# Moving the routing one-hots of GpSimd in a fused decoder layer: behind rstd, and into the next iteration

## The chip, the cores and the metric

The kernel runs on one core of a Trainium2 chip. The metric is the device time of one execution in microseconds (us). Five engines take part: TensorE (PE in the profile, its weight loads PEld), VectorE (DVE), ScalarE (ACT), GpSimd (POOL), and SyncE (SP), which here issues nearly all DMAs. They run their own instruction streams in order and meet at semaphores.

## The reference, cut to what matters

```python
x = _layernorm(x + _L0_attn_ref(x, ...))                    # windowed self attention, 4 heads
x = _layernorm(x + _L0_xattn_ref(x, ctx_1024, ctx_1024, ...))   # cross attention, 16 heads
x = _layernorm(x + _L0_ffn_ref(x, ...))                     # top-2 of 8 experts

def _L0_ffn_ref(x, Ws, bs, Wg, Wu, Wd):
    xt = x.reshape(-1, d)
    logits = xt @ Ws + bs
    topk_w, topk_idx = jax.lax.top_k(logits, 2)
    topk_w = jax.nn.softmax(topk_w, axis=-1)
    combine = jnp.sum(one_hot(topk_idx, 8) * topk_w[..., None], axis=1)
    g, u = einsum("td,edf->tef", xt, Wg), einsum("td,edf->tef", xt, Wu)
    y = einsum("tef,efd->ted", silu(g) * u, Wd)
    return einsum("ted,te->td", y, combine).reshape(b, n, d)
```

x is 16 batches of 100 tokens of 256 numbers, the context 16 batches of 361 rows. All is float32. The kernel computes the expert part for chosen tokens alone. So it sorts the 3200 pairs of token and expert into 32 tiles of 128 rows, and the list of rows is built on the chip while the cross attention still runs.

## The kernel before, in words

Three stages follow one another: self attention (8 pairs of batches, until about 105 us of the span), cross attention (one loop over batches, until about 400 us), and the experts (32 tiles, until the end). The change touches the cross attention alone.

**The loop of the cross attention.** Its variable `i` runs from -1 to 16. The order on every engine is written out by hand. In one iteration TensorE takes 16 heads, `h` = 0 to 15: for each head the query scores of batch `i + 1` (`query_scores`, L1610) and the transposed key scores of batch `i` (`key_scores`, L1621), and between the heads pieces of other work. VectorE takes the maximum over each row of query scores (L2167), ScalarE the exponential of the key scores (L1937). The maxima must be subtracted before the exponential. They go in through the matmul itself, as bfloat16 rows: GpSimd splits eight heads' maxima into three bfloat16 parts (`split_maximum`, four instructions, L1419 to L1426), TensorE turns them (`turn_maximum`, L1651), and ScalarE writes them into the tile of keys and queries (L1942). There are two halves of heads. `split_maximum(i, 1)` stands first in GpSimd's iteration and TensorE wants it at head 4; `split_maximum(i + 1, 0)` stands in the middle, and TensorE wants it at head 12.

**Keys and queries in parts.** Keys and queries of batch `i + 2` are split into three bfloat16 parts: VectorE's first part (L2174) and rest (L2179), ScalarE's second part (L1961), VectorE's third part (L2184), and GpSimd's `copy_first`, two copies (L1431, L1432) of the first part to other places. This is done for two halves. `copy_first(i + 2, 0)` waits for the VectorE cast at head 2, `copy_first(i + 2, 1)` for the one at head 7. SyncE then stacks the parts by DMA; TensorE uses them one iteration later.

**The tail of a batch.** For batch `i - 1` GpSimd adds a constant to the residual (`x1b`, L1471) and, after VectorE's moments at head 10 (L2206), computes `rstd` (`cve` L1492, `crstd` L1494); VectorE then writes x2 at head 13.

**The routing.** The sixteen batches are routed in five groups: batches 0 to 3, 4 to 7, 8 to 11, 12 to 14, and 15. `GROUP_AT = {6: 0, 10: 1, 14: 2}` tells at which iteration a group's logits are ranked. One iteration later, at 7 and 11, VectorE computes each pair's place in the lists and splits it into tile and lane (`split`, at head 5, semaphore `split_ok`, L355 and L356). For each batch and each of its two choices, `hot(k)` then makes a pair of one-hot matrices: `vt` (L364, which tile) and `ln` (L365, which lane, times the token's number). That is 8 values of `k` for a group of four batches. Groups 0 and 1 are done on GpSimd, groups 2 and 3 on VectorE. TensorE multiplies the eight pairs (`enter_group`, L371) at head 12 of iterations 8 and 12, just ahead of `turn_maximum(i + 1, 0)`.

The ring of one-hots has 8 places, so a group fills it whole.

Of the kernel before, what the change touches and what calls it, by code (L numbers as in the profile page):

```python
# [17 lines left out]
NB, L, D = 16, 100, 256  # L18
# [51 lines left out]
GROUPS = ((0, 4), (4, 8), (8, 12), (12, 15), (15, 16))  # L70
RK = slice(L + E, L + E + 4 * E)
LS = slice(RK.stop, RK.stop + P)
GROUP_AT = {c1 + 2: g for g, (_, c1) in enumerate(GROUPS[:3])}
# [1028 lines left out]
def attention(nc, until_experts, ps, ident, x, xT, wqT, wqkvT, bqk, bqkv, wop, w2T, b2, cross, cross_sources, x1d, x1Td, ctxT,  # L1102
# [3 lines left out]
    with ExitStack() as ctx:  # L1106
# [133 lines left out]
        def stages(i):  # L1240

            return 0 <= i + 2 < NB, 0 <= i + 1 < NB, 0 <= i < NB, 0 <= i - 1 < NB
# [3 lines left out]
        with nc.Block() as block:  # L1246
# [121 lines left out]
            def _(pool):  # L1368
# [46 lines left out]
                def split_maximum(b, half):  # L1415

                    pool.wait_ge(max_ok, H * b + HH * (half + 1))
                    wait(pool, mT_mm[half], b)
                    pool.tensor_copy(part(half, 0), mx[:, half, :]).then_inc(mxp_step[half], 1)  # L1419
                    pool.wait_ge(mxp_step[half], 3 * b + 1)  # L1420
                    pool.tensor_tensor(mxr[:, half, :], mx[:, half, :], part(half, 0),
                                       ALU.subtract).then_inc(mxp_step[half], 1)
                    pool.wait_ge(mxp_step[half], 3 * b + 2)
                    pool.tensor_copy(part(half, 1), mxr[:, half, :]).then_inc(mxp_step[half], 1)
                    pool.wait_ge(mxp_step[half], 3 * b + 3)
                    pool.tensor_tensor(part(half, 2), mxr[:, half, :], part(half, 1),  # L1426
                                       ALU.subtract).then_inc(mxp_ok[half], 1)

                def copy_first(b, m):
                    pool.wait_ge(k1_ok, 2 * b + m + 1)  # L1430
                    pool.tensor_copy(parts[:, m, 0:3:2, 0:CTX], parts[:, m, 4:5, 0:CTX].to_broadcast([P, 2, CTX]))  # L1431
                    pool.tensor_copy(parts[:, m, 3:6:2, CTX:KQ],  # L1432
                                     parts[:, m, 4:5, CTX:KQ].to_broadcast([P, 2, L])).then_inc(hi_ok, 1)
# [18 lines left out]
                for i in ITER[1:]:  # L1452
                    kq, s, t, tail = stages(i)
                    if t:
                        split_maximum(i, 1)
                    if i == NB - 1:
                        pool.wait_ge(R.cw_out, 16 * 2)
                    if i - 1 in GROUP_AT:
                        R.weights(pool, GROUP_AT[i - 1])
                    if i in GROUP_AT:  # L1460
                        R.below(pool, GROUP_AT[i])
                    if kq:
                        copy_first(i + 2, 0)
                    if i == 13:
                        R.join(pool)
                    if i == NB:
                        R.below(pool, 3)
                    if tail:
                        pool.wait_ge(x1_in, 16 * i)
                        pool.wait_ge(c_ok, 1)  # L1470
                        pool.tensor_tensor(x1b[:, :], x1b[:, :], cbc[:, :], ALU.add).then_inc(x1b_ok, 1)  # L1471
                    if i == NB - 1:
                        for u in range(2):
                            pool.wait_ge(kq_in[u], 16 * SLOTS * NB)
                        pool.wait_ge(t_mm, H * (NB - 1))
                        pool.wait_ge(v_mm, 2 * NB)
                        pool.wait_ge(R.x2_out, 32 * GROUPS[1][1])
                        pool.wait_ge(R.full_ok, 8)
                        for u in range(3):
                            X.gather(pool, Step(0, u), GROUPS[1][1] * L)  # L1480
                    if i < NB - 1 and i - 1 in GROUP_AT:
                        g = GROUP_AT[i - 1]
                        pool.wait_ge(R.split_ok, 2 * g + 2)
                        for k in range(2 * GROUPS[g][0], 2 * GROUPS[g][0] + 4):
                            R.hot(pool, k)
                    if kq:
                        copy_first(i + 2, 1)
                    if s:
                        split_maximum(i + 1, 0)
                    if tail:  # L1490
                        pool.wait_ge(mv_ok, i)
                        pool.tensor_scalar(ve[:, :], mv[:, 1:2], EPS, None, ALU.add).then_inc(ve_ok, 1)  # L1492
                        pool.wait_ge(ve_ok, i)
                        pool.tensor_tensor(rstd[:, :], ve[:, :], mhalf[:, :], ALU.pow).then_inc(rstd_ok, 1)  # L1494
                    if i in GROUP_AT:
                        R.kept(pool, GROUP_AT[i])
                    if i < NB - 1 and i - 1 in GROUP_AT:
                        g = GROUP_AT[i - 1]
                        for k in range(2 * GROUPS[g][0] + 4, 2 * GROUPS[g][1]):
                            R.hot(pool, k)  # L1500
                    if i == 3:
                        R.late_constants(pool)
                    if i == NB - 1:
                        X.constants(pool)
                        X.gather(pool, Step(0, 3), GROUPS[1][1] * L)
                    if i == NB:
                        R.kept(pool, 3)
                        R.weights(pool, 3)
# [941 lines left out]
```

## Time and profile before

| | |
|---|---|
| median of 3 timed runs | 663.36 us (662.55 to 664.28) |
| span of the profiled execution, first to last instruction | 659.8 us |
| the median less that span | 3.56 us |
| TensorE busy (PE) in the span | 623.2 us, 94% |
| VectorE, ScalarE, GpSimd busy | 57%, 48%, 44% |
| mean granted TensorE clock | 0.978 |
| share of PE in the chain that ended last | 82% |

The profile is of one execution, and no time of it is recorded beside its span. The span is a little shorter than the timed runs, which also hold what lies before the first and behind the last instruction. An engine that is busy for 94% of a span leaves 6% of waiting, and the list of TensorE's waits says behind whom. In the timelines each row is an instruction, or several alike, with its start, its duration, its engine and line, and in brackets the idle time of the engine ahead of it and who ended that.

### The profile page before, as it was taken

How to read it: one execution, taken by the hardware profiler on the slowest of the kernel's cores; microseconds unless marked ns; L12 is line 12 of the kernel's file. 1: busy time of each engine (PE TensorE's matmuls, PEld its weight loads, DVE VectorE, ACT ScalarE, POOL GpSimd, SP SyncE). 2: the span in 40 equal slices, each digit the busy share in tenths (PEclk: the TensorE clock that was granted, in tenths of full speed). 3: DMA queues.
4: the chain of work that ended last, by engine and by line, in shares of the span. 5: the costliest groups of instructions: out<-in, count | busy, mean ns of one | idle time of the engine just before them, and what ended most of it. 6: DMA issues, size and time to landing. Idle time of an engine off the chain costs nothing.

```text
span 659.8 us, 16890 instructions
## 1 busy us (share of the span) xinstructions
PE 623.2 (94%) x5909; PEld 531.4 (81%) x5910; DVE 375.0 (57%) x997; ACT 314.6 (48%) x813; POOL 292.8 (44%) x526
## 2 busy tenths in 40 slices
PE   7999978999999998999899979999999999999994
PEld 6999955677777776777677768899999999999994
DVE  3778786777777876788677857322222222222245
ACT  2455452777777766777667675121121222112124
POOL 4345465333463349444764252424343342425244
PEclk9999995999999999999989999999999999999998
DMA  8332204565666654444343348688676777666543
GB/s 245 109 93 75 64 28 128 161 195 179 203 191 193 191 136 127 111 127 116 104 109 103 91 143 292 227 271 224 203 212 225 234 231 218 211 196 204 180 138 140
DMA packets 73298, 109.37 MB, mean 166 GB/s; under 512 B 9802, under 2 KB 50834, under 8 KB 72466
## 3 DMA queue, kind: packets, MB, share of 16 engines
q1 hardware_dynamic: 67282, 100.40, 48.9%
q0 software_dynamic: 5952, 8.14, 5.5%
q8 instruction: 38, 0.62, 0.4%
q14 instruction: 26, 0.21, 0.1%
HBM read 73.77 MB, written 12.44 MB: 131 GB/s over the span
## 4 chain that ended last, share of the span: by engine, by line
PE 82%; DVE 7%; POOL 3%; issue 3%; ACT 2%; DMA 1%; SPq 0%; POOLq 0%; DVEq 0%; ACTq 0%
PE ps L804 22%; PE ps L853 11%; PE ps L1610 6%; PE ps L1662 6%; PE ps L1684 6%; PE ps L1637 5%; PE ps L1621 5%; PE ps L1542 3%; PE ps L1705 2%; PE ps L1670 2%; PE ps L1550 2%; PE ps L1531 2%; PE ps L1587 1%; POOL r_ln L365 1%; PE ps L784 1%
## 5 line engine op out<-in xcount | busy, mean ns | idle before, releaser
L2167 DVE TENSOR_REDUCE cmx<-ps 100x1 f32<-100x361 f32 x256 | 134.6, 531 | 61.1 <-PE ps L1610 56.7
L804 PE MATMUL ps<-xsT,W 128*128 128x128 f32 x1408 | 164.5, 275 | 0.0
L804 PEld LDWEIGHTS ps<-xsT,W 128*128 128x128 f32 x1408 | 160.6, 192 | 0.3 <-issue 0.2
L1937 ACT ACTIVATE cpr<-ps 128x300 f32<-128x300 f32 x256 | 104.7, 419 | 58.6 <-PE ps L1621 58.0
L1610 PE MATMUL ps<-st 96*100 96x361 bf16 x256 | 85.7, 338 | 4.7 <-DVE cmx L2167 3.4
L1621 PEld LDWEIGHTS ps<-st 120*128 120x128 bf16 x768 | 62.6, 102 | 32.6 <-issue 9.2
L853 PE MATMUL ps<-WD,hT 128*128 x384 | 88.1, 379 | 0.5 <-issue 0.5
L1621 PE MATMUL ps<-st 120*128 120x100 bf16 x768 | 76.6, 208 | 4.3 <-ACT st L1942 2.0
L853 PEld LDWEIGHTS ps<-WD,hT 128*128 128x128 f32 x384 | 70.6, 190 | 8.9 <-issue 0.5
L1008 DVE TENSOR_SCALAR y<-ps,wt 128x256 f32<-128x256 f32 x28 | 13.6, 484 | 106.3 <-PE ps L853 106.3
L719 POOL DMA_INDIRECT accd<-y,si x28 | 44.9, 1605 | 64.6 <-DMA accd<-y,si 54.5
L885 ACT ACTIVATE sg<-ps 128x512 f32<-128x512 f32 x32 | 19.1, 596 | 95.2 <-PE ps L804 81.5
L1431 POOL COPY parts<-parts 128x722 bf16<-128x722 bf16 x32 | 27.9, 873 | 67.9 <-DVE parts L2174 67.9
L1684 PE MATMUL ps<-cwv_sb,cx 128*128 128x256 f32 x192 | 53.2, 400 | 0.0
L1610 PEld LDWEIGHTS ps<-st 96*100 96x100 bf16 x256 | 32.5, 127 | 23.8 <-DVE cmx L2167 13.8
L1662 PE MATMUL ps<-cx,cwk_sb 128*128 128x361 f32 x128 | 47.6, 495 | 0.0
L1637 PE MATMUL ps<-cpr,cva 128*32 128x100 f32 (+1 forms) x1536 | 47.0, 255 | 0.0
L700 POOL DMA_INDIRECT xs<-x2d,gi x32 | 32.7, 1023 | 25.7 <-POOL gi L697 25.7
L993 DVE TENSOR_TENSOR hT<-sg,ps 128x128 f32<-128x128 f32 x32 | 9.2, 288 | 52.8 <-ACT sg L888 52.8
L877 ACT ACTIVATE wt<-xs 128x8 f32<-128x8 f32 x32 | 6.7, 209 | 63.5 <-PE ps L784 61.9
L1637 PEld LDWEIGHTS ps<-cpr,cva 128*32 128x32 f32 (+1 forms) x1536 | 32.7, 110 | 5.1
L1684 PEld LDWEIGHTS ps<-cwv_sb,cx 128*128 128x128 f32 x192 | 33.4, 193 | 2.6
(270 smaller groups left out, 1033.8 us busy)
## 6 DMA issues: line engine op xcount, KB each, us to landing
W<-in_wgu SPq DMA_DIRECT2D x32, 1408.0 KB, 6.5
st<-parts SPq DMA_DIRECT2D x192, 115.2 KB, 2.5
WD<-in_wd SPq DMA_DIRECT2D x6, 1024.0 KB, 5.5
cx<-in_ctxT SPq DMA_DIRECT2D x16, 361.0 KB, 4.1
x_sb<-in_x SPq DMA_DIRECT2D x8, 200.0 KB
x1d<-x SPq DMA_DIRECT2D x8, 200.0 KB
x1Td<-x1T SPq DMA_DIRECT2D x8, 200.0 KB, 3.5
x1T_sb<-x1Td SPq DMA_DIRECT2D x16, 100.0 KB, 3.7
```

What stands on the lines that cost most here:

```text
L700: pool.indirect_dma_start(self.xs[:, t.slot, :], None, self.x2d[0:known, :], bass.IndirectOffsetOnAxis(ap=self.gi[:, t.slot:t.slot + 1], a ...
L719: pool.indirect_dma_start(self.accd, bass.IndirectOffsetOnAxis(ap=self.si[:, t.par:t.par + 1], axis=0), self.y[:, t.par, :], None, compute ...
L804: mm = pe.matmul(out[:, i * P:(i + 1) * P], self.columns(t, k, c), self.xsT[:, t.par, k, :], start=(k == 0), stop=(k == KC - 1))
L853: mm = pe.matmul(ps[:, bank, 0:D], hT[:, t.par, c, :], WD[:, c, bass.ds(e, 1), :], start=(c == 0), stop=(c == FC - 1))
L1431: pool.tensor_copy(parts[:, m, 0:3:2, 0:CTX], parts[:, m, 4:5, 0:CTX].to_broadcast([P, 2, CTX]))
L1610: pe.matmul(ps[0:L, B_S + h % 2, 0:CTX], st[b % NX][0:SR, h, CTX:KQ], st[b % NX][0:SR, h, 0:CTX], start=True, stop=True).then_inc(s_mm, 1)
L1621: mm = pe.matmul(ps[:, B_T + h % 2, c * L:(c + 1) * L], st[b % NX][:, h, FROM[c]:FROM[c] + P], st[b % NX][:, h, CTX:KQ], start=True, stop= ...
L1637: mm = pe.matmul(ps[j * VC:(j + 1) * VC, B_O, g * L:(g + 1) * L], va[b % 2][0:n, c, h, :], pr[0:n, h % (2 * HG), c * L:(c + 1) * L], start ...
L1662: mm = pe.matmul(ps[:, M0 + m, 0:CTX], wk_sb[:, k, m * P:(m + 1) * P], cx[b % NX][:, k, :], start=(k == 0), stop=(k == KC - 1))
L1684: mm = pe.matmul(ps[:, bank, o:o + D], cx[b % NX][:, k, FROM[c]:FROM[c] + P], wv_sb[:, k, :], start=(k == 0), stop=(k == KC - 1))
L1937: act.activation(pr[:, h % (2 * HG), :], ps[:, B_T + h % 2, 0:NCH * L], ACT.Exp).then_inc(exp_ok, 1)
L2167: dve.tensor_reduce(mx[:, half, hh:hh + 1], ps[0:L, B_S + h % 2, 0:CTX], AX_X, ALU.max).then_inc(max_ok, 1)
```

## The change

GpSimd's order within the loop changes, for groups 0 and 1. No other engine's stream changes, and no instruction is added or removed.

```diff
-                    if i < NB - 1 and i - 1 in GROUP_AT:
-                        g = GROUP_AT[i - 1]
-                        pool.wait_ge(R.split_ok, 2 * g + 2)
-                        for k in range(2 * GROUPS[g][0], 2 * GROUPS[g][0] + 4):
+                    if i < NB - 1 and i - 2 in GROUP_AT:
+                        g = GROUP_AT[i - 2]
+                        for k in range(2 * GROUPS[g][0] + 4, 2 * GROUPS[g][1]):
                             R.hot(pool, k)
                     if kq:
                         copy_first(i + 2, 1)
...
                         R.kept(pool, GROUP_AT[i])
                     if i < NB - 1 and i - 1 in GROUP_AT:
                         g = GROUP_AT[i - 1]
-                        for k in range(2 * GROUPS[g][0] + 4, 2 * GROUPS[g][1]):
+                        pool.wait_ge(R.split_ok, 2 * g + 2)
+                        for k in range(2 * GROUPS[g][0], 2 * GROUPS[g][0] + 4):
                             R.hot(pool, k)
```

Between the two places stand `copy_first(i + 2, 1)`, `split_maximum(i + 1, 0)` and `rstd`. The condition `i - 1 in GROUP_AT` is met by a group at iteration 7 and 11, `i - 2 in GROUP_AT` at 8 and 12. The call of `kept` is for iterations 6, 10 and 14 and so is never in one iteration with these one-hots. The lines behind the first place move up by one: `cve` is L1491 and `crstd` L1493 in the kernel after.

GpSimd in iteration 7, before. The first two rows are the last of the first four one-hot pairs, then come `copy_first(9, 1)`, `split_maximum(8, 0)` and `rstd`, and the last two rows are the first of the other four pairs. In brackets stand the semaphores that an instruction waits for.

```order
L364 TENSOR_SCALAR r_vt<-r_tiles,r_vb 100x104
L365 TENSOR_SCALAR r_ln<-r_lanes,r_lane,r_tok 100x128
L1431 COPY parts<-parts 128x2x361 [waits c_k1_ok]
L1432 COPY parts<-parts 128x2x100
L1419 CAST mxp<-cmx 100x8 [waits mT_mm0,c_max_ok]
L1421 TENSOR_TENSOR mxr<-cmx,mxp 100x8 [waits mxp_step0]
L1424 CAST mxp<-mxr 100x8 [waits mxp_step0]
L1426 TENSOR_TENSOR mxp<-mxr,mxp 100x8 [waits mxp_step0]
L1492 TENSOR_SCALAR cve<-cmv 100x1 [waits c_mv_ok]
L1494 TENSOR_TENSOR crstd<-cve,mhalf2 100x1 [waits c_ve_ok]
L364 TENSOR_SCALAR r_vt<-r_tiles,r_vb 100x104
L365 TENSOR_SCALAR r_ln<-r_lanes,r_lane,r_tok 100x128
```

The same place after. The first row follows straight on `x1b`, and the last two rows are the first of the first four pairs.

```order
L1431 COPY parts<-parts 128x2x361 [waits c_k1_ok]
L1432 COPY parts<-parts 128x2x100
L1419 CAST mxp<-cmx 100x8 [waits mT_mm0,c_max_ok]
L1421 TENSOR_TENSOR mxr<-cmx,mxp 100x8 [waits mxp_step0]
L1424 CAST mxp<-mxr 100x8 [waits mxp_step0]
L1426 TENSOR_TENSOR mxp<-mxr,mxp 100x8 [waits mxp_step0]
L1491 TENSOR_SCALAR cve<-cmv 100x1 [waits c_mv_ok]
L1493 TENSOR_TENSOR crstd<-cve,mhalf2 100x1 [waits c_ve_ok]
L364 TENSOR_SCALAR r_vt<-r_tiles,r_vb 100x104 [waits r_split_ok]
L365 TENSOR_SCALAR r_ln<-r_lanes,r_lane,r_tok 100x128
```

Ahead of the split of the maxima there are four pairs fewer in iteration 7; behind `rstd` there are four pairs in both.

GpSimd in iteration 8, before: `x1b`, `copy_first(10, 1)` and `split_maximum(9, 0)`.

```order
L1471 TENSOR_TENSOR x1b<-x1b,cbc 100x256 [waits c_c_ok,c_x1_in]
L1431 COPY parts<-parts 128x2x361 [waits c_k1_ok]
L1432 COPY parts<-parts 128x2x100
L1419 CAST mxp<-cmx 100x8 [waits mT_mm0,c_max_ok]
L1421 TENSOR_TENSOR mxr<-cmx,mxp 100x8 [waits mxp_step0]
L1424 CAST mxp<-mxr 100x8 [waits mxp_step0]
L1426 TENSOR_TENSOR mxp<-mxr,mxp 100x8 [waits mxp_step0]
```

The same place after; the first two rows are the last of the group's eight pairs, and three more pairs and `x1b` stand ahead of them.

```order
L364 TENSOR_SCALAR r_vt<-r_tiles,r_vb 100x104
L365 TENSOR_SCALAR r_ln<-r_lanes,r_lane,r_tok 100x128
L1431 COPY parts<-parts 128x2x361 [waits c_k1_ok]
L1432 COPY parts<-parts 128x2x100
L1419 CAST mxp<-cmx 100x8 [waits mT_mm0,c_max_ok]
L1421 TENSOR_TENSOR mxr<-cmx,mxp 100x8 [waits mxp_step0]
L1424 CAST mxp<-mxr 100x8 [waits mxp_step0]
L1426 TENSOR_TENSOR mxp<-mxr,mxp 100x8 [waits mxp_step0]
```

Four pairs now stand ahead of this copy and of the split of the maxima of batch 9. Iterations 11 and 12 change in the same way.

## Rows read from the trace of the kernel before

**Rows 1.** The page: busy time of PE, and the granted clock in 40 slices.
```profile
PE 623.2 (94%) x5909; PEld 531.4 (81%) x5910; DVE 375.0 (57%) x997; ACT 314.6 (48%) x813; POOL 292.8 (44%) x526
...
PEclk9999995999999999999989999999999999999998
```

**Rows 2.** Waits of PE over the span: total, times, longest (us).
```profile
PE ps L1651 <- POOL mxp L1426: 4.4, 2, 2.2
...
PE ps L1699 <- DVE at L2193: 3.0, 5, 0.9
```

**Rows 3.** Timeline of PE, iterations 7 and 11: start, us, engine, line [idle before].
```profile
253.86 0.48 PE L1723 MATMUL ps<-ws_sb,x2T 128*100 128x8 f32 x4
256.55 0.26 PE L1651 MATMUL ps<-negid,mxp 100*120 100x100 bf16 x1 [2.21 <-POOL mxp L1426]
...
329.67 0.26 PE L1651 MATMUL ps<-negid,mxp 100*120 100x100 bf16 x1 [2.21 <-POOL mxp L1426]
```

**Rows 4.** Timeline of POOL, iteration 7 and the start of iteration 8.
```profile
246.79 0.56 POOL L364 TENSOR_SCALAR r_vt<-r_tiles,r_vb 100x104 f16<-100x104 f16 x1 [0.99 <-DVE r_lane L356]
...
248.13 1.62 POOL L364 TENSOR_SCALAR r_vt<-r_tiles,r_vb 100x104 f16<-100x104 f16 x1
...
254.47 0.78 POOL L1431 COPY parts<-parts 128x722 bf16<-128x722 bf16 x1
...
256.30 0.20 POOL L1426 TENSOR_TENSOR mxp<-mxr,mxp 100x8 bf16<-100x8 f32 x1
...
257.35 0.63 POOL L364 TENSOR_SCALAR r_vt<-r_tiles,r_vb 100x104 f16<-100x104 f16 x1
...
261.86 0.79 POOL L365 TENSOR_SCALAR r_ln<-r_lanes,r_lane,r_tok 100x128 f16<-100x128 f16 x1
...
263.48 0.91 POOL L1426 TENSOR_TENSOR mxp<-mxr,mxp 100x8 bf16<-100x8 f32 x1
```

**Rows 5.** Timeline of POOL in iterations without one-hots.
```profile
213.44 0.79 POOL L1431 COPY parts<-parts 128x722 bf16<-128x722 bf16 x1 [3.35 <-DVE parts L2174]
...
215.68 0.20 POOL L1426 TENSOR_TENSOR mxp<-mxr,mxp 100x8 bf16<-100x8 f32 x1
217.02 0.22 POOL L1492 TENSOR_SCALAR cve<-cmv 100x1 f32<-100x1 f32 x1 [1.14 <-DVE cmv L2206]
217.32 1.32 POOL L1494 TENSOR_TENSOR crstd<-cve,mhalf 100x1 f32<-100x1 f32 x1
...
280.98 0.79 POOL L1431 COPY parts<-parts 128x722 bf16<-128x722 bf16 x1 [3.15 <-DVE parts L2174]
...
282.44 0.72 POOL L1471 TENSOR_TENSOR x1b<-x1b,cbc 100x256 f32<-100x256 f32 x1
```

**Rows 6.** Timeline of DVE, iterations 7 and 8.
```profile
249.04 0.39 DVE L2174 CAST parts<-kf 128x461 bf16<-128x461 f32 x1
...
252.38 0.18 DVE L2206 BATCH_NORM_AGGREGATE cmv<-cstats 100x2 f32<-100x6 f32 x1
...
262.68 0.41 DVE L2174 CAST parts<-kf 128x461 bf16<-128x461 f32 x1
...
267.15 0.71 DVE L2184 TENSOR_TENSOR parts<-rf,parts 128x361 bf16<-128x361 f32 x2
...
272.75 0.70 DVE L2184 TENSOR_TENSOR parts<-rf,parts 128x361 bf16<-128x361 f32 x2
```

**Rows 7.** Timeline of PE, the next uses of the maxima, iterations 8 and 12.
```profile
265.20 0.21 PE L1651 MATMUL ps<-negid,mxp 100*120 100x100 bf16 x1
...
274.26 0.21 PE L1651 MATMUL ps<-negid,mxp 100*120 100x100 bf16 x1
...
339.37 0.21 PE L1651 MATMUL ps<-negid,mxp 100*120 100x100 bf16 x1
```

**Rows 8.** Windows of 1 us: busy PE, PEld, DVE, ACT, POOL, granted clock, DMA.
```profile
257.00:258.00 1.00, 1.00 (x31) 0.77 (x29) 0.86 (x2) 0.84 (x2) 1.00 (x3) 1.00 0.71 184
...
331.00:332.00 1.00, 1.00 (x17) 0.56 (x8) 0.12 (x1) 0.71 (x2) 1.00 (x3) 0.50 0.64 182
```

## The prediction, made before the kernel after had run

> **What bounds the kernel now.** I read the page first. TensorE is busy for 94% of the span [rows 1], so a change pays only where TensorE stands still. The list of its waits is next, and it has one entry that belongs to the changed code: `turn_maximum` (L1651) waited for GpSimd's split of the maxima (L1426) 2 times, 4.4 us in all [rows 2]. Then I looked up where these two waits are. They are at 256.55 and 329.67 us, each 2.21 us long [rows 3], which is head 12 of iterations 7 and 11, the iterations in which GpSimd makes one-hots. Third is GpSimd's timeline there [rows 4]. It starts the four pairs at 246.79, as soon as the split of the places is there. They end at 254.47. Only then come the two copies and the split of the maxima, which ends at 256.50, and TensorE goes on at 256.55. GpSimd has no idle time in this chain, so what it does there is paid in full beyond 254.34, when TensorE had finished its logits (253.86 + 0.48, [rows 3]).
>
> **Iteration 7, what is removed.** With the four pairs gone from there, the copy waits for VectorE's cast, which ends at 249.43 (249.04 + 0.39, [rows 6]). From the start of the copy to the end of the split an iteration without one-hots takes 215.88 - 213.44 = 2.44 us [rows 5]. So the maxima are ready at about 249.5 + 2.44 = 251.9, which is 2.4 us ahead of 254.34. The wait of 2.21 us goes whole. What stands next there is `query_scores` of the same head and then the usual chain; in the iterations without one-hots the trace shows no TensorE wait at this place, as the list has only the two [rows 2].
>
> **Iteration 7, what moves behind rstd.** VectorE's moments end at 252.56 (252.38 + 0.18, [rows 6]). From the start of `cve` to the end of `crstd` it takes 218.64 - 217.02 = 1.62 us [rows 5], so GpSimd begins the first four pairs at about 254.2. The wait for `split_ok` costs nothing there, since it was met at about 246.7 before the old first pair [rows 4]. Before, the other four pairs stood here and began at 257.35. They took 262.65 - 257.35 = 5.30 us [rows 4]. That gives 259.5 now. Behind them is `split_maximum(8, 1)`, until 264.39 before, 1.74 us behind the last pair, one of its four instructions having taken 0.91 us [rows 4]. So it ends at 261.3 at the latest by these rows, 0.4 us behind the cast for which the next copy waits. TensorE wants it at 265.20 - 2.21 = 262.99 [rows 3, 7]. It is hidden, with 1.7 us of room.
>
> **Iteration 8, what is added.** TensorE wants the next half of maxima at 274.26 - 2.21 = 272.05 [rows 3, 7]. The first cast of VectorE ends at 263.09 - 2.21 = 260.88 [rows 3, 6]. GpSimd's two copies and `x1b` take 283.16 - 280.98 = 2.18 us [rows 5], so four pairs begin at about 263.1. How long they take has two ends in the rows. Undisturbed it is 5.30 us, and next to VectorE's part work, as in iteration 7 before, it is 254.47 - 246.79 = 7.68 us [rows 4]. The reason is seen in the second `vt`: 1.62 us against 0.56 for the first [rows 4].
> - At 5.30: the pairs end at 268.4, copies and split 2.44 later at 270.9. No wait is left.
> - At 7.68: the pairs end at 270.8. The copies and split then take 256.50 - 254.47 = 2.03 us [rows 4], since the cast has long been done, and end at 272.8. TensorE waits about 0.8 us.
>
> I take the second. VectorE's two-instruction L2184 stands at 267.15 and 272.75 before [rows 6], so at 264.94 and 270.54 now, in the way of the pairs or the copy just as in iteration 7. The wait left is 0.8 us, and if GpSimd comes to the first copy only at 261.3, the 0.4 us make it 1.2. The one-hots themselves are wanted a little earlier by `enter_group`, just ahead of `turn_maximum`. They are there by 270.8 and do not decide.
>
> The Trainium skill says why the moved pairs should meet the same trouble. "SBUF — State Buffer", section "SBUF: two separate sides", says that VectorE and GpSimd share a port pair as an exclusive lock, that a VectorE instruction with two SBUF inputs or in a two-port mode takes it for its whole length, and that the loser waits. By that rule the place in the iteration counts: a pair moved to where VectorE adds and casts the parts pays for it again. The 1.62 us of that `vt`, with L2184 at work on VectorE, agrees.
>
> **The rest of what moves.** No DMA is issued by the moved instructions. SyncE waits for `copy_first(i + 2, 1)` before it stacks the parts. That copy ends 4 us earlier in iteration 7, and in iteration 8 about 3 us later than it did relative to TensorE; the stack is used only at head 8 of the next iteration, some 12 us on. I cost it at nothing. `crstd` in iteration 8 comes about 0.9 us behind the maxima, as before in iteration 7, where the wait at L1651 was the only one.
>
> **The sum.** Per group 2.21 - 0.8 = 1.4 us, for two groups 2.8 us. Iteration 12 is taken to be like 8.
>
> **The clock.** Behind the second of the two waits TensorE's granted clock is 0.50, the 1.2 GHz level, in the window from 331; behind the first it stays at 1.00, which is 2.4 GHz [rows 8]. The way from there to the next L1651 is 339.37 - 329.67 = 9.70 us against 265.20 - 256.55 = 8.65 us [rows 3, 7], so this fall cost 1.05 us. It came behind a wait of 2.21 us. The 40 slices of 16.5 us show a lower clock only in the seventh, the 21st and the last [rows 1], which leaves none behind most of the five waits of up to 0.9 us at L1699 [rows 2]. With waits of 0.8 us I expect none. Against the profiled execution the sum is then 659.8 - 2.8 - 1.05 = 655.9 us of span, and with the 3.56 us between span and median 659.5. But one wait of two was followed by a fall, and I don't know in how many of the timed runs it was. So I take half of it, 0.5 us, off the median: 663.36 - 2.8 - 0.5 = 660.0 us.
>
> The Trainium skill, "TensorE: Matmul & The Clock Gate", section "HAM oscillation — how this bites in real kernels", says that a matmul engine that pauses for data falls back to the low level and does the next work cold. The fall behind the second wait agrees, the first wait does not.
>
> **Rivals.**
> 1. *Forecast*: the wait shrinks to about 0.8 us and moves one iteration on. 660.0 us, own range 659.2 to 661.3. Chance 0.58.
> 2. *All hidden*: the pairs in iteration 8 take nearer to 5.3 us, or the copies slip between VectorE's instructions. For it: one pair of L364 and L365 is 1.3 us undisturbed, and there is 1.1 us of room then. Against it: L2184 twice in the way. 663.36 - 4.42 - 0.5 = 658.4 us. Chance 0.20.
> 3. *The wait moves whole*: the same pairs, copies and split stand ahead of the same `turn_maximum`, only one iteration later, and the profile would show 2.2 us at iterations 8 and 12. For it: the queue is the same. Against it: in iteration 7 the pairs had to wait for `split_ok` until 246.79, 0.99 us [rows 4], and now they don't; `enter_group` and the undelayed VectorE add a few tenths more. GpSimd would have to be 1.4 us later than I have it. 663.4 us, no change. Chance 0.16.
> 4. *Slower, GpSimd's debt adds up*: the first four pairs behind `rstd` take 7.68 us too, from 254.2 to 261.9. The split of the other half follows until 263.7, and TensorE waits 0.7 us at head 4 of iteration 8. The copy and `x1b` then end at 265.9, the other pairs at 273.6, the split at 275.6. TensorE, ready at 272.05 + 0.7, waits 2.9 us. That is 3.6 us against 2.21, so 1.4 us lost per group: 663.36 + 2.8 = 666.2 us. It turns the sign from the point at which the first four pairs take 1.1 us more than 5.30, as 0.8 + 0.4 + 1.1 is the old wait. The 5.30 us were measured behind this very `rstd`, which speaks against it. Chance 0.06.
>
> **How the numbers follow.** What a measurement of this kernel can tell from no change is about 0.3%, 2.0 us, so 661.4 and 665.3 are the bounds. Case 2 and most of case 1 are faster, 0.20 + 0.54 = 0.74. Case 3 and the rest of case 1 are within, 0.20. Case 4 is slower, 0.06. The range is from 658.2 (case 2, with the fall of the clock saved almost whole) to 662.3 (a wait of 1.7 us left per group): what is left out is most of case 3, case 4 and a little of case 2, 2 in 10.
>
> **What would show it.** In the profile after, the L1651 rows of iterations 7 and 11 have no idle time; those at head 12 of iterations 8 and 12 have 0.5 to 1.2 us behind L1426; the one at head 4 of 8 and 12 has none. GpSimd's last four pairs begin about 2.2 us behind the first cast's end, and take about 7 us. The granted clock has no 0.50 window near 330. I am wrong in the size if the pairs in iteration 8 take under 6 us or over 8.5, and in the cause if iteration 7 still waits at L1651.

## The result, and the profile after

| | before | after |
|---|---|---|
| timed runs | 662.95 us median of 4 (661.51 to 664.28) | 656.90 us median of 4 (655.57 to 657.65) |
| ratio after to before, 95% interval | | 0.9904 (0.9882 to 0.9925) |
| span of the profiled execution | 659.8 us | 655.7 us |
| mean granted TensorE clock | 0.978 | 0.984 |

The change makes the kernel about 6 us faster. The forecast was 660.0 us with a range from 658.2 to 662.3, so the sign was right and the size was not: it had 3.4 us. A ratio is as recorded with its interval, and need not be the quotient of the two medians; where they tell different amounts, both are given. The two profiled spans differ by 4.1 us alone, because the profiled execution after lost 1.9 us before the loop reached iteration 7 (L1651 at head 4 of iteration 7 stands at 245.60 before and 247.51 after), where the kernels are the same. In the four runs of after, and in 56 of 64 runs of before, the time lies 1.9 to 2.1 us above the run's own span. So the 3.56 us ahead of the prediction probably set the median of before against the span of a faster execution. The forecast was taken off the median and does not hang on it.

The page of after, busy times and the granted clock in 40 slices, to be held against [rows 1]:

```profile
PE 623.2 (95%) x5909; PEld 531.7 (81%) x5910; DVE 373.1 (57%) x997; ACT 314.9 (48%) x813; POOL 292.5 (45%) x526
...
PEclk9999996899999999999999999999999999999998
```

TensorE does the same 623.2 us of work. The dip of the clock in the 21st slice is gone; the one in the seventh and eighth lies at the end of self attention and the first heads of the cross attention, from 98 us on, as before. TensorE stands still there too, for 2.0 and 2.4 us in both kernels (96 to 101 us, L1577).

TensorE's waits over the span of after (total, times, longest):

```profile
PE ps L1577 <- ACT a_pr L1920: 4.6, 3, 2.4
PE ps L1610 <- DVE cmx L2167: 4.6, 6, 2.6
PE ps L1699 <- DVE at L2193: 3.0, 5, 0.9
```

The entry of L1651 behind GpSimd's L1426, 4.4 us in [rows 2], is gone from the list. The timeline of TensorE in iterations 7 and 8 of after:

```profile
256.11 0.23 PE L1651 MATMUL ps<-negid,mxp 100*120 100x100 bf16 x1
...
273.35 0.63 PE L371 MATMUL ps<-r_ln,r_vt 100*104 100x128 f16 x8
273.93 0.26 PE L1651 MATMUL ps<-negid,mxp 100*120 100x100 bf16 x1
```

The row at 256.11 has no idle time, where [rows 3] has 2.21 us. And the timeline of GpSimd:

```profile
251.41 1.57 POOL L1431 COPY parts<-parts 128x722 bf16<-128x722 bf16 x1 [3.70 <-DVE parts L2174]
...
254.02 0.20 POOL L1426 TENSOR_TENSOR mxp<-mxr,mxp 100x8 bf16<-100x8 f32 x1
...
256.20 0.56 POOL L364 TENSOR_SCALAR r_vt<-r_tiles,r_vb 100x104 f16<-100x104 f16 x1
...
260.67 0.79 POOL L365 TENSOR_SCALAR r_ln<-r_lanes,r_lane,r_tok 100x128 f16<-100x128 f16 x1
...
262.23 0.45 POOL L1426 TENSOR_TENSOR mxp<-mxr,mxp 100x8 bf16<-100x8 f32 x1
...
264.86 0.55 POOL L364 TENSOR_SCALAR r_vt<-r_tiles,r_vb 100x104 f16<-100x104 f16 x1
...
266.71 1.29 POOL L365 TENSOR_SCALAR r_ln<-r_lanes,r_lane,r_tok 100x128 f16<-100x128 f16 x1
...
268.64 1.28 POOL L365 TENSOR_SCALAR r_ln<-r_lanes,r_lane,r_tok 100x128 f16<-100x128 f16 x1
...
270.43 0.79 POOL L365 TENSOR_SCALAR r_ln<-r_lanes,r_lane,r_tok 100x128 f16<-100x128 f16 x1
271.17 0.79 POOL L1431 COPY parts<-parts 128x722 bf16<-128x722 bf16 x1
...
272.20 0.85 POOL L1419 CAST mxp<-cmx 100x8 bf16<-100x8 f32 x1
...
273.68 0.20 POOL L1426 TENSOR_TENSOR mxp<-mxr,mxp 100x8 bf16<-100x8 f32 x1
```

The maxima of iteration 7 are ready at 254.22, 1.9 us ahead of TensorE. The four pairs behind `rstd` take 5.22 us (256.20 to 261.42), against 5.30 in [rows 4]. Those in iteration 8 take 6.31 us (264.86 to 271.17), and the maxima come at 273.88, when TensorE has just finished the list matmuls.

**Where the time came from.** The starts of L1651 are a ruler: there are two in each iteration, and the way from one to the next shows what each half iteration costs TensorE. In us, from the timelines of the profiled executions:

| way to L1651 at | before | after | difference |
|---|---|---|---|
| iteration 7, head 12 | 10.95 | 8.60 | -2.35 |
| iteration 8, head 4 | 8.65 | 8.64 | -0.01 |
| iteration 8, head 12 | 9.06 | 9.18 | +0.12 |
| iteration 9, head 4 | 8.77 | 8.82 | +0.05 |
| iteration 11, head 12 | 10.95 | 8.59 | -2.36 |
| iteration 12, head 4 | 9.70 | 8.63 | -1.07 |
| iteration 12, head 12 | 9.09 | 9.38 | +0.29 |
| iteration 13, head 4 | 8.86 | 8.88 | +0.02 |

The sum is -5.31 us: 4.71 from the two waits and their neighbourhood, 1.07 from the fall of the clock, and 0.47 given back in the other rows. (A fall is a stretch in which the granted clock is at 0.50.) Before, the way with the wait in it was followed by a fall of the clock in one case of two. What the experiments had to settle is how much the clock is worth on average, since the timed difference is 6 us, and why so little was given back in iterations 8 and 12.

### The profile page after: what moved, and what is told of

The parts are those of the page before. It is cut to its first block, busy times and chain, and to the rows that moved or that the text cites. A ratio compares the mean times of both kernels' runs of the same rounds, so it can differ in the third digit from the quotient of the medians.

```text
span 655.7 us, 16890 instructions
## 1 busy us (share of the span) xinstructions
PE 623.2 (95%) x5909; PEld 531.7 (81%) x5910; DVE 373.1 (57%) x997; ACT 314.9 (48%) x813; POOL 292.5 (45%) x526
## 4 chain that ended last, share of the span: by engine, by line
PE 82%; DVE 8%; POOL 3%; issue 3%; ACT 2%; DMA 1%; POOLq 0%; SPq 0%; DVEq 0%; ACTq 0%
PE ps L804 23%; PE ps L853 12%; PE ps L1610 6%; PE ps L1684 6%; PE ps L1662 6%; PE ps L1637 5%; PE ps L1621 5%; PE ps L1542 3%; PE ps L1705 2%; PE ps L1531 2%; PE ps L1550 2%; PE ps L1670 2%; PE ps L1587 1%; DVE cmx L2167 1%; PE ps L784 1%
## 5 line engine op out<-in xcount | busy, mean ns | idle before, releaser
L1431 POOL COPY parts<-parts 128x722 bf16<-128x722 bf16 x32 | 29.5, 923 | 68.8 <-DVE parts L2174 68.8
```

## The experiments

In all of them the ruler above is read beside the time. Where the pairs are placed by a plan, the two places of the loop read

```diff
+                    for at, g, lo, hi in AHEAD:      # ahead of copy_first(i + 2, 1); BEHIND: behind rstd and kept
+                        if i == at:
+                            if lo == 0:
+                                pool.wait_ge(R.split_ok, 2 * g + 2)
+                            for k in range(2 * GROUPS[g][0] + lo, 2 * GROUPS[g][0] + hi):
+                                R.hot(pool, k)
```

and the entries are (iteration, group, first pair, last pair + 1). These kernels have a few lines more, so L364 and L1426 of GpSimd are L366 and L1428 in them, and L1651 of TensorE is L1656.

### One group at a time

```diff
+AHEAD = ((8, 0, 4, 8), (11, 1, 0, 4))     # g0_only: group 0 new, group 1 old
+BEHIND = ((7, 0, 0, 4), (11, 1, 4, 8))
```

> Only group 0 (iterations 7 and 8) has the new order, group 1 the old. Theory A, the waits alone: the L1651 wait of iteration 7 is gone, that of iteration 11 stays at 2.2 us; the way from L1651 at head 4 of iteration 7 to the one at head 12 of iteration 9 (45.7 us before, 43.5 after) shortens by 2.2 us, and the time falls by about 2.2 us, to a ratio of 0.9967. Theory B, the clock rides on the wait of iteration 11: the same, and the fall to 1.2 GHz behind 329 us is still seen in the profile. Rival C, the two groups are not independent (what is late in one is made up by slack elsewhere): less than 1 us.

Measured: 659.30 us median of 11 against 662.36 of 28, ratio 0.9937 (0.9914 to 0.9961), so 3.1 us by the medians and 4.2 us (2.6 to 5.7) by the ratio: more than the 2.2 us of the wait alone. The way that the expectation names is 43.80 us in this run, and 46.02 us before, not 45.7.

```diff
+AHEAD = ((7, 0, 0, 4), (12, 1, 4, 8))     # g1_only: group 0 old, group 1 new
+BEHIND = ((7, 0, 4, 8), (11, 1, 0, 4))
```

> Only group 1 (iterations 11 and 12) has the new order, group 0 the old. Theory A, the waits alone: as much as group 0 gives, 2.1 us, ratio 0.9968. Theory B, the clock fall belongs to the wait of iteration 11 in most executions: 3.1 us, ratio 0.9953, and no window at 0.50 behind either wait, that of iteration 7 being left. If the fall is a matter of where the waits happen to lie in time, it may now follow the wait of iteration 7 instead.

Measured: 659.32 us median of 12 against the same 662.36, ratio 0.9959 (0.9938 to 0.9981). That is 3.0 us by the medians, 2.7 (1.3 to 4.1) by the ratio. Each group gives about half of the 6 us, so rival C is out, and so is theory B in the form that group 1 alone gains by the clock.

The clock decides between the theories. TensorE of g0_only, where the wait of iteration 11 is left, and the windows behind it (busy PE, PEld, DVE, ACT, POOL, granted clock, DMA):

```profile
326.77 0.34 PE L1656 MATMUL ps<-negid,mxp 100*120 100x100 bf16 x1 [2.21 <-POOL mxp L1428]
```

```profile
326.00:328.00 2.00, 1.23 (x17) 0.93 (x21) 0.55 (x2) 0.30 (x1) 1.77 (x6) 0.58 0.33 81
328.00:330.00 2.00, 2.00 (x28) 1.41 (x20) 0.84 (x2) 1.55 (x5) 2.00 (x4) 0.50 0.70 194
330.00:332.00 2.00, 2.00 (x10) 1.45 (x9) 1.06 (x2) 1.12 (x3) 2.00 (x4) 0.50 0.75 163
332.00:334.00 2.00, 2.00 (x11) 1.24 (x10) 0.40 (x1) 0.55 (x2) 1.60 (x6) 0.71 0.75 204
```

In g1_only the wait of iteration 7 is left:

```profile
256.71 0.26 PE L1656 MATMUL ps<-negid,mxp 100*120 100x100 bf16 x1 [2.22 <-POOL mxp L1428]
```

```profile
256.00:258.00 2.00, 1.28 (x21) 1.04 (x25) 0.75 (x2) 0.48 (x2) 1.77 (x6) 0.73 0.36 87
258.00:260.00 2.00, 2.00 (x26) 1.41 (x19) 0.63 (x2) 1.58 (x4) 2.00 (x4) 0.50 0.71 189
260.00:262.00 2.00, 2.00 (x14) 1.28 (x13) 1.04 (x2) 0.92 (x4) 2.00 (x4) 0.92 0.77 167
```

The clock is at 0.50, the 1.2 GHz level, behind the wait that is left, whichever it is. In g0_only the next L1651 comes 11.09 us later instead of 8.63, a fall that cost 2.46 us; in g1_only 9.67 instead of 8.64, 1.03 us. The fall belongs to neither group. It follows the wait.

### The second half of the move alone

```diff
+AHEAD = ((7, 0, 0, 4), (8, 0, 4, 8), (11, 1, 0, 4), (12, 1, 4, 8))     # second_only
+BEHIND = ()
```

> The first four pairs stand where they stood before, ahead of the copy in iterations 7 and 11; only the last four move, to iterations 8 and 12. Theory A, GpSimd's queue ahead of each L1651: iteration 7 keeps its 2.2 us, and in iteration 8 GpSimd, free sooner, begins the last four pairs at the same distance behind the first cast as in the kernel after, so they end earlier than TensorE's L1651 of iteration 8 by nothing or 0.1 us: the time is as before, within 0.5 us. Rival D, the last four pairs behind rstd cost something of their own (through x2 or the split at head 4): the time falls by about 1 us or more.

Measured: 663.95 us median of 10 against 662.36, ratio 1.0018 (0.9996 to 1.0040). The waits of iterations 7 and 11 are there (2.22 us each), with a fall behind both, 9.66 and 9.73 us to the next L1651. Iterations 8 and 12 take 9.18 us to head 12, 0.1 us more than before. So moving the last four pairs on brings nothing by itself, and rival D is out; the gain is in the first four, which no longer stand ahead of the maxima.

### All eight pairs behind rstd

```diff
+AHEAD = ()                                # all_behind
+BEHIND = ((7, 0, 0, 8), (11, 1, 0, 8))
```

> All eight pairs of a group stand behind rstd of iteration 7 (11), none in iteration 8 (12). Theory A: no wait at head 12 of iteration 7. The pairs take 10.6 us from about 8.7 us behind the first L1651 of the iteration, so the split for head 4 of iteration 8 is ready some 3.1 us late: a wait of about 3.1 us there, and a fall of the clock of 1.1 us behind it. Against before that is 3.1 - 2.35 = 0.8 us more per group, and perhaps a part of a wait at head 12 of iteration 8: ratio 1.002 to 1.005. If waits at head 4 are absorbed elsewhere, the time is that of the kernel after, 0.990.

Measured: 668.05 us median of 6 against 663.36 of 19, ratio 1.0074 (1.0046 to 1.0101), slower than before. TensorE in the two iterations, with the maxima of the other half:

```profile
264.89 0.26 PE L1656 MATMUL ps<-negid,mxp 100*120 100x100 bf16 x1 [3.25 <-POOL mxp L1428]
...
340.83 0.34 PE L1656 MATMUL ps<-negid,mxp 100*120 100x100 bf16 x1 [3.77 <-POOL mxp L1428]
```

The waits are 3.25 and 3.77 us where 3.1 was expected. The way in which they lie is 12.05 us in iteration 8, 3.42 more than 8.63, and the one behind it 10.29 instead of 9.06. In iteration 12 the same two are 12.60 and 11.77. The mechanism is the expected one. The size was short mainly by what the fall behind the second of these waits cost, 2.7 us (11.77 - 9.09) where 1.1 was expected; the first cost 1.2. The room behind `rstd` is four pairs, as in the kernel after, and the 2.1 us between the maxima and TensorE there (262.68 and 264.75). One pair more, of 1.3 us, might fit by these rows; no run tried it.

### Twelve waits

Four pairs' worth of idle work for GpSimd in ten more iterations, on top of the kernel before. The result is used by nobody.

```diff
+                    if i in (2, 3, 4, 5, 6, 8, 9, 10, 12, 13):
+                        pool.wait_ge(at_ok, i)
+                        for k in range(4):
+                            wait(pool, dummy_ok, dummies[0])
+                            pool.tensor_scalar(dummy_v[:, :], R.tiles[:, :], R.tok[:, 0:1], None,
+                                               ALU.is_equal).then_inc(dummy_ok, 1)
+                            pool.tensor_scalar(dummy_l[:, :], R.lanes[:, :], R.tok[:, 0:1], R.tok[:, 1:2], ALU.is_equal,
+                                               ALU.mult).then_inc(dummy_ok, 1)
+                            dummies[0] += 2
                     if kq:
                         copy_first(i + 2, 1)
```

> The kernel before with four pairs of the same two instructions as work of no use on GpSimd, in iterations 2 to 6, 8 to 10, 12 and 13 too, ahead of the copy, each begun when VectorE has written the attended rows of head 5. It makes a wait at L1651 in ten more iterations, of 2.5 to 3.2 us each by the place at which the work begins (some 0.7 us behind the old one) and 16 more semaphores. Theory A: the span grows by 25 to 32 us plus 1.05 us for each fall of the clock. If a fall follows each wait of over 2 us, there are 12; if it is a matter of chance as in the kernel before (one of two), some 6. If none, the fall at 330 us in the kernel before had another cause than the wait.

Measured: 707.83 us median of 4 against 662.36, ratio 1.0692 (1.0651 to 1.0733), so 45 us more. The profile has the twelve waits at L1651, from 2.21 to 3.20 us. Behind every one of the twelve the granted clock is at 0.50 for a while. The windows around the first of them, which ends at 168.16:

```profile
166.00:168.00 2.00, 0.00 (x0) 0.00 (x0) 0.00 (x0) 0.00 (x0) 1.77 (x7) 1.00 0.00 0
168.00:170.00 2.00, 1.84 (x36) 1.50 (x37) 1.17 (x3) 1.24 (x2) 0.89 (x3) 0.94 0.55 141
170.00:172.00 2.00, 2.00 (x11) 1.48 (x10) 1.28 (x3) 1.47 (x6) 0.76 (x4) 0.50 0.66 178
172.00:174.00 2.00, 2.00 (x10) 1.19 (x10) 0.31 (x1) 0.46 (x2) 0.02 (x1) 0.71 0.88 218
174.00:176.00 2.00, 2.00 (x40) 1.66 (x39) 1.14 (x4) 1.56 (x6) 0.10 (x1) 1.00 0.99 379
```

The next way is 0.9 to 1.2 us longer than in before without a fall in seven cases, and 2.0 to 2.6 us longer in five, 18.8 us in all. TensorE's list of waits:

```profile
PE ps L1663 <- POOL mxp L1429: 31.7, 12, 3.2
```

(L1663 is `turn_maximum` here.) That is 27.3 us more than the 4.4 us of before, and with 18.8 us, less the one fall of before, it makes up 45 of the 46.6 us by which the ruler from head 12 of iteration -1 to head 12 of iteration 14 is longer. The waits were as expected, the falls dearer: five of the twelve cost twice what I had put. "If a fall follows each wait of over 2 us" is the case that came out. The Trainium skill's rule, from "TensorE: Matmul & The Clock Gate", section "HAM oscillation — how this bites in real kernels", that pauses of a matmul engine put it back to the low level again and again, agrees with twelve of twelve. The page's own case is a wait of some 3 to 5 us for each piece of data. Here 2.2 to 3.2 us were enough, and the measurement decides.

The sizes can be told apart, too. In windows of 0.1 us the profiles of this run, of before, g0_only, g1_only, second_only and all_behind have 19 falls behind L1651. Seven began 0.1 to 0.8 us before TensorE went on, while it still stood still; each of these lasted 6.8 us and cost 2.0 to 2.7 us. Twelve began 0.1 to 1.6 us after TensorE had gone on; each of these lasted 3.4 us and cost 0.9 to 1.2 us.

### TensorE kept at work while it waits

The last doubt is whether the fall is due to TensorE standing still or to GpSimd's lateness in some other way. So in the kernel before TensorE gets matmuls that nobody uses, ahead of the two waits. Ahead of them stands one more wait for a semaphore, `v_ev`. Nothing else is changed.

```diff
                 def turn_maximum(b, half):
+                    if half == 0 and b in (8, 12):
+                        pe.wait_ge(v_ev, 2 * b + 1)
+                        for _ in range(N_BUSY):           # 17 in kept_busy, 12 in kept_busy_12
+                            pe.matmul(ps[0:L, M1, 0:L], ident[:, 0:L], ident[:, 0:L], start=True, stop=True)
                     pe.wait_ge(mxp_ok[half], b + 1)
```

> The kernel before, with 17 matmuls of no use on TensorE ahead of its wait at L1651 in iterations 7 and 11, so that it works for about 2.0 of the 2.21 us in which it stood still. Theory A', a wait of 2.2 us costs its own length and then a fall of the clock, about 1.1 us more: the two maxima still come at the same time, so the ways over the two waits stay at 10.9 to 11.1 us, but the ways behind them are both 8.65 us, with the clock at 1.00, and the time falls by 2.0 to 2.4 us against before, to about 0.9967. Rival W, the falls have nothing to do with the standing still (they come with the time in the span): the time stays within 0.5 us, and windows at 0.50 are seen behind one or both places.

Measured: 663.01 us median of 12 against 663.36, ratio 0.9985 (0.9967 to 1.0003), so the forecast of 0.9967 was missed. I had sized the filler wrongly. TensorE in iteration 7:

```profile
255.94 3.23 PE L1646 MATMUL ps<-ident 128*100 128x100 f32 x34
259.00 0.21 PE L1656 MATMUL ps<-negid,mxp 100*120 100x100 bf16 x1
```

The 17 matmuls are 34 records and take 3.05 us to the L1651 row (here L1656), not 2.0, so each of the two ways is 11.66 us and 1.4 us are lost in all. The time is even so not above that of before, and there is no fall behind either (8.61 us to the next, clock 1.00). With 12 matmuls the size is right:

> As the run with 17 matmuls of no use ahead of L1651 in iterations 7 and 11, which took 3.05 us a time and so made each of the two ways 11.66 us instead of 10.95, now with 12, some 2.15 us a time. They end just before the maxima are there, so the ways are 10.95 us again, and nothing of the waits is saved. Theory A': the falls behind both are gone (8.6 us to the next L1651, the clock at 1.00), and the time is 2.0 to 2.4 us under before, ratio 0.9967. Rival W, the falls cost nothing on average or come in any case: within 0.5 us of before.

Measured: 659.94 us median of 12 against 663.10 of 17, ratio 0.9951 (0.9930 to 0.9973). TensorE in iteration 7 has no idle time left ahead of the maxima:

```profile
253.29 2.34 PE L1646 MATMUL ps<-ident 128*100 128x100 f32 x24
255.66 0.26 PE L1656 MATMUL ps<-negid,mxp 100*120 100x100 bf16 x1
```

The ways are 10.97 and 10.97 us, as before, and behind them 8.66 us twice. The windows behind the two places:

```profile
254.00:258.00 4.00, 3.87 (x59) 3.14 (x57) 1.67 (x4) 1.71 (x5) 3.69 (x11) 1.00 0.36 94
258.00:262.00 4.00, 4.00 (x49) 2.92 (x49) 1.99 (x5) 2.68 (x9) 3.92 (x7) 1.00 0.77 176
...
328.00:332.00 4.00, 3.87 (x55) 2.82 (x54) 2.41 (x5) 2.54 (x7) 3.73 (x9) 1.00 0.51 131
332.00:336.00 4.00, 4.00 (x50) 3.08 (x49) 1.92 (x5) 2.59 (x8) 3.77 (x9) 1.00 0.74 181
```

The maxima come as late as ever and all of the 2.2 us are still spent, but the kernel is 3.2 us faster (1.8 to 4.6 by the interval). That is what the two falls cost, by time. The share of the low clock in the timed runs, worked out further below, puts it at the lower end of this interval. Rival W is out: TensorE's standing still is what brings these falls, and not the lateness of GpSimd.

### VectorE's third part made narrow

In the kernel after, L2184 of iterations 8 and 12 works on 4 columns; the third parts of the keys and queries of batches 10 and 14 are left out.

```diff
+                def narrow_third(b, m):
+                    dve.wait_ge(k2_ok, 2 * b + m + 1)
+                    dve.tensor_tensor(parts[:, m, 5, 0:4], rf[:, m, 0:4], parts[:, m, 3, 0:4],
+                                      ALU.subtract).then_inc(k3_ok, 1)
...
-                            third_part(i + 2, 0)
+                            (narrow_third if i in (8, 12) else third_part)(i + 2, 0)
```

and so for the other half.

> The kernel after with VectorE's third part (L2184) made 4 columns wide in iterations 8 and 12, so the keys of batches 10 and 14 keep a wrong third part: computation left out. It tells what of the pairs' time in iteration 8 is waiting for VectorE. If L2184 is in the way, as the prediction had it: the four pairs take 5.3 us plus what the cast and the rest (L2174, L2179) still cost, 5.9 us instead of 6.36, and the copies with the split 2.03 us instead of 2.71; the idle time ahead of L1651 of iterations 8 and 12 is none. If it is not in the way, both stay as they are.

Measured: 656.17 us, 2 runs, ratio to before 0.9890 (0.9867 to 0.9913), which the timing can't tell from the kernel after. GpSimd in iteration 8:

```profile
263.63 0.54 POOL L364 TENSOR_SCALAR r_vt<-r_tiles,r_vb 100x104 f16<-100x104 f16 x1
...
265.47 0.79 POOL L365 TENSOR_SCALAR r_ln<-r_lanes,r_lane,r_tok 100x128 f16<-100x128 f16 x1
...
268.37 0.79 POOL L365 TENSOR_SCALAR r_ln<-r_lanes,r_lane,r_tok 100x128 f16<-100x128 f16 x1
...
270.14 0.19 POOL L1419 CAST mxp<-cmx 100x8 bf16<-100x8 f32 x1
```

The pairs take 5.5 us (263.63 to 269.1) instead of 6.3 (5.9 was expected), and the first cast of the maxima 0.19 instead of 0.85. The ways to head 12 of iterations 8 and 12 are 9.07 and 9.09 us, those of before. So what iterations 8 and 12 give back in the kernel after, 0.12 and 0.29 us, goes away with VectorE's L2184, which GpSimd met once in the pairs and once behind them. Not all of the 0.8 us in the pairs is a wait for L2184 itself. In the kernel after the third pair is stretched too (268.64, 1.28 us), beside VectorE's L2179; with the pairs ahead of it shorter, none of that size is left.

### After again, and two better orders

The kernel after was timed again in five rounds:

> The kernel after once more, for a narrower interval. By the profiles so far: 4.7 us of waits and their neighbourhood, less 0.5 us that iterations 8 and 12 are longer, plus two falls of the clock of 1.1 us on average: 6.4 us, ratio 0.9903.

Measured: 658.36 us median of 6 (653.84 to 658.74) against 663.10 of 17, ratio 0.9906 (0.9870 to 0.9943). The medians differ by 4.7 us, and the ratio tells 6.2 us (3.8 to 8.6). The mean of all 10 runs of after is 5.8 us under that of all 64 of before. The ruler is that of the first profile of it, to 0.01 us.

```diff
+AHEAD = ((7, 0, 0, 2), (8, 0, 6, 8), (11, 1, 0, 2), (12, 1, 6, 8))     # split_242
+BEHIND = ((7, 0, 2, 6), (11, 1, 2, 6))
```

> In each of groups 0 and 1 two pairs stand ahead of the copy in iteration 7 (11), four behind rstd, and two ahead of the copy in iteration 8 (12). GpSimd's queue: in iteration 7 the maxima were ready 1.8 us ahead of TensorE in the kernel after, two pairs cost 2.7 us, part of which lies in the 2.8 us that GpSimd stood idle there, and some 1 us of waiting for VectorE, so no wait appears; in iteration 8 two pairs fewer take the 0.1 to 0.3 us of lateness away. The ways to L1651 at head 12 of iterations 8 and 12 are 9.06 and 9.09 us as before (9.18 and 9.38 in the kernel after). Time: 0.5 us under the kernel after, ratio to before about 0.9895, which the timing may not tell. If the two pairs are too many in iteration 7, its L1651 waits again, by up to 1 us, and the ratio is 0.993.

Measured: 656.04 us median of 6 against 663.36, ratio 0.9885 (0.9864 to 0.9906). The ways to head 12 of iterations 7, 8, 11 and 12 are 8.59, 9.06, 8.60 and 9.09 us: no wait at L1651 anywhere, and the 0.4 us given back are regained. The profile shows this; the timing can't tell it from after.

The last run takes that order and removes another wait of the list in [rows 2], that of L1699:

```diff
-                            if h == 5:
+                            if h == 6:
                                 R.sums(dve, g)
```

> The split of the pairs into 2, 4 and 2, and VectorE's two routing sums (L237, L240) moved from ahead of the attended rows of head 5 to head 6, in iterations 6, 10 and 14. There TensorE waited 0.89 us at L1699 for the attended rows, behind these two sums of 0.61 and 0.41 us. The wait goes: 3 x 0.89 = 2.7 us at most, 2 us if what they delay at head 6 costs something; ratio 0.985 against 0.9885 without it. No fall of the clock followed these waits, so nothing comes on top. If the two sums only move the wait to the next user of VectorE, it stays at 0.9885.

Measured: 653.06 us median of 6 (652.37 to 655.45) against 663.10, ratio 0.9854 (0.9821 to 0.9887). The waits for the attended rows (L1699, here L1704) are down from 3.0 us to 0.4 in the list, and the ways to head 12 of iterations 6, 10 and 14 are 9.01, 9.07 and 9.08 us against 9.70, 9.76 and 9.94. That is 2.2 us, by the ruler. It has the lowest median of all, about 10 us under before. Its interval touches that of split_242, so the 2.2 us rest on the ruler.

## Why the prediction was wrong, point by point

**What bounds the kernel now: right.** Both waits of 2.21 us were GpSimd's, they were on the path, and they are gone. The room gained in iteration 7 was 1.9 us, where the prediction had 2.4: the first copy took 1.57 us, not 0.79, beside VectorE's L2179 (251.70, 0.63 us).

**"The wait of 2.21 us goes whole": right, and a little small.** On the ruler it is worth 2.35 us each time. There are 0.14 us that the wait's own row doesn't show; where they lie is not shown.

**The pairs behind rstd: right.** 5.2 us for the four, and no wait at head 4 of iteration 8, where the prediction had 1.7 us of room. The prediction has TensorE there at 262.99. The profiled execution of after is 1.77 us later than the times of the prediction (256.11 at the head before, where it had 254.34), and L1651 stands at 264.75. The maxima were there 2.1 us earlier.

**"I take the second", 7.68 us for the pairs in iteration 8 and 0.8 us of waiting: wrong in size, too high by 1.1 us in all.** TensorE's readiness was right to 0.1 us: 272.05 + 1.77 = 273.82, and L1651 started at 273.93. GpSimd's start too, 263.1 + 1.77 against 264.86. But the four pairs took 6.3 us, not 7.68. The 7.68 us of [rows 4] hold three meetings with VectorE, one of them with the second L2184. In iteration 8 the pairs are over before that instruction starts, and it meets the first cast of the split instead (0.85 us). I had charged it to the pairs, and put 2.03 us on top for copies and split as if they met nothing. With 6.31 us for the pairs and 2.71 us for copies and split the maxima come at 273.88. What was left, on the ruler, is 0.12 and 0.29 us, and 0.07 in the two ways behind, 0.48 us where the prediction had 1.6. Iteration 12 was taken to be like 8; there the pairs took 6.05 us and the second copy met L2184 (0.66 us instead of 0.35). By the signs that the prediction named, 6.3 us for the pairs did not count as wrong in the size, as it lies between 6 and 8.5; but no wait of 0.5 to 1.2 us is in the list.

**"One wait of two was followed by a fall ... So I take half of it, 0.5 us": the step that failed most.** This term of the sum was mis-sized: 0.5 us where the runs show about 2. The prediction had the mechanism and drew its frequency from a sample of two. In the six waits of 2.2 us that the profiles of before, g0_only, g1_only and second_only show, five were followed by a fall, costing 1.07, 2.46, 1.03, 1.01 and 1.10 us; the one in iteration 7 of before, from which I argued, is the exception. Twelve waits had twelve falls. It also belonged to both waits, not to one. How much it is in the timed runs can be worked out from their mean granted clocks, since twice (1 - mean clock) times the span is the time at the low level. Over 64 runs of before it is 28.0 us, over the 10 of after 22.0, so 6.0 us less. Other falls are in these shares too, and they vary: one of 3.4 us near 15 to 20 us is in four of thirteen profiles, and those around 98 to 119 us take 13.6 us in some and 17.1 in others. But six kernels have no fall in the loop (after, both kept_busy, narrow_third, split_242, sums_later), and the mean of their 48 runs is 22.1 us. In the profiles a low time of 3.4 us cost 1.07 us (before) and one of 6.8 us 2.46 us (g0_only), about a third. That gives 1.9 to 2.2 us for the two falls together, where the prediction had 0.5. The run kept_busy_12 alone has 23.9 us against 28.5 of the runs of before beside it, which would be 1.4 to 1.7 us, and its time is lower by 3.2 (1.8 to 4.6). So the size is known to about 1 us only.

**The sum redone.** 4.7 for the two waits, less 0.5 given back, plus 1.9 to 2.2 for the clock is 6.1 to 6.4 us, which the measured 6.05 us, and the 6.2 us (3.8 to 8.6) of the repetition, agree with. Of the 2.8 us by which the forecast fell short, 1.1 are the wait left over, 0.3 the waits' neighbourhood and some 1.5 the clock.

**The rivals.** *All hidden* was nearest in the place of the waits: iterations 8 and 12 are nearly clean. But its time, 658.4 us, had the same half fall in it and missed too. *The wait moves whole* and *the debt adds up* did not happen. The debt can be had, though: with all eight pairs behind `rstd` the kernel is 0.7% slower than before, by that mechanism at that place. The Trainium skill's lock of "SBUF — State Buffer", section "SBUF: two separate sides", agrees: with L2184 nearly taken away the pairs go from 6.3 to 5.5 us. What I did wrong was not the rule. I took over the 7.68 us of another place as a sum, with a meeting in it that here lies behind the pairs.

**The range** ended at 658.2 us below, which was the best case with "the fall of the clock saved almost whole". One fall at its smallest size was all that it allowed. With a short fall behind one wait and a long one behind the other (1.07 and 2.46 us), case 2 would come to 663.36 - 4.42 - 3.5 = 655.4.

What stays open: why the fall is missing behind the first wait of the profiled before, and what decides when a fall begins, and so whether it lasts 3.4 us or 6.8. Behind waits of the same 2.2 us it began from 0.45 us before TensorE went on to 1.4 us after. A pause of 2 us is not needed for a fall either: near 15 to 20 us, where four profiles have one, no wait of TensorE is over 1.4 us.

## What to carry to other kernels

On an in-order engine, work without a deadline stands well behind each item that the critical engine waits for, and is cut so that it fits between two of them: four pairs fitted behind `rstd`, eight cost 0.7%. A pause of TensorE can have a second price behind it, here after 19 of 20 pauses of 2.2 us and more at L1651, which the list of waits doesn't show: look at the way to the next instruction of the same kind, and at the clock, and add it for each pause, not for the one in which it happened to show. When a duration is borrowed from another place, list the instructions of the other engine that lie in it, and move each with its time rather than as a sum.

## What the runs showed of the hardware

- After waits of 2.2 to 3.8 us at L1651 TensorE's clock went from 2.4 to 1.2 GHz for a time in 19 of 20 cases, 12 of 12 in one profile; after waits of 0.9 us at L1699 it did not. The price was 0.9 to 1.2 us in the twelve falls of 3.4 us, which began after TensorE had gone on, and 2.0 to 2.7 in the seven of 6.8 us, which began while it still stood still.
- Matmuls of no use in the pause, 12 of them with 2.34 us in their row, kept the clock up and made the kernel 0.5% faster (0.3 to 0.7%) with nothing else changed but a semaphore wait ahead of them.
- Two GpSimd instructions of 100x104 and 100x128 in float16 take 0.53 and 0.79 us, and up to 1.6 us (L364, [rows 4]) and 1.75 us (L365, in split_242) when VectorE's two-input float32 work on SBUF lies beside them.
- Run to run this kernel varies by 6 us (660.0 to 666.0 in 28 runs of before), some 0.9%. So a part of 0.4 us, as that of split_242, can be read from a profile alone and not from the times.
